# Tile-wise scratch, column-half first loads, x added by Pool in the FFN, statistics one tile ahead, FFN steps between the last tiles

**Profiler page.** One profiled execution on the slowest core, in us unless ns is written; L12 is line 12 of the kernel. 1 busy time (PEld: TensorE's weight loads), 2 busy tenths in 40 slices (PEclk: granted clock), 3 DMA queues, 4 the chain that ended last, 5 costly groups with the idle time before them and its releaser, 6 DMA issues.

```text
span 1746.1 us, 29715 instructions; the slowest of 8 cores (1722.2 to 1746.1 us)
## 1 busy us (share of the span) xinstructions
PE 1431.9 (82%) x9385; PEld 842.6 (48%) x9447; DVE 1176.9 (67%) x2038; ACT 896.6 (51%) x1256; POOL 466.8 (27%) x502
## 2 busy tenths in 40 slices
PE   0337987787877788769999999999999999999988
PEld 0113443343433344446656656555665665655553
DVE  3425556567767672677787777877778777777773
ACT  1435545347567662555555555555555555555550
POOL 2112232232232230012322322323232232232224
PEclk9767889899889998989999999999999999999999
DMA  9698999658998872200111110110111111011010
GB/s 282 131 205 163 206 208 218 154 108 196 173 183 184 189 188 55 85 13 25 38 39 47 37 61 25 61 37 25 62 37 39 48 37 61 25 62 37 25 49 37
DMA packets 99178, 168.36 MB, mean 96 GB/s; under 512 B 46400, under 2 KB 62800, under 8 KB 99024
## 3 DMA queue, kind: packets, MB, share of 16 engines
q1 hardware_dynamic: 79072, 94.13, 22.0%
q10 hardware_dynamic: 19584, 71.31, 17.2%
q0 software_dynamic: 368, 1.01, 0.3%
HBM read 123.81 MB, written 42.62 MB: 95 GB/s over the span
## 4 chain that ended last, share of the span: by engine, by line
PE 32%; DVE 24%; DMA 15%; ACT 12%; issue 11%; POOL 2%; SPq 2%; DVEq 1%; ACTq 1%; POOLq 0%
PE bk L471 8%; PE bk L484 7%; PE bk L486 6%; ACT tapA L619 5%; DVE tapA L860 5%; DVE n2T L913 4%; DMA stg<-fw1t 4%; PE bT L471 4%; DVE mx L879 4%; DVE y L864 3%; DMA scr_r<-xr 3%; DVE xn L770 3%; DMA scr_n<-xglu 2%; DMA scr_n<-nT 2%; PE bk L454 2%
## 5 line engine op out<-in xcount | busy, mean ns | idle before, releaser
L484 PE MATMUL bk<-q,n2T 128*128 128x512 fp8e4 x1024 | 388.8, 380 | 76.3 <-DVE n2T L913 76.3
L486 PE MATMUL bk<-q,n2T 128*128 128x512 fp8e4 x1024 | 389.4, 380 | 0.0
L471 PE MATMUL bk<-nTw,q 128*128 128x258 bf16 x2728 | 362.6, 275 | 11.7 <-DVE y L864 11.7
L471 PEld LDWEIGHTS bk<-nTw,q 128*128 128x128 fp8e4 x2728 | 266.5, 98 | 117.7 <-issue 17.9
L619 ACT ACTIVATE tapA<-bk,cb_c,cw_c 128x256 f32<-128x256 f32 x341 | 192.0, 564 | 223.4 <-PE bk L471 126.6
L379 POOL TENSOR_TENSOR qt<-h2a,s2b 128x1024 f32<-128x1024 f32 x64 | 150.5, 2357 | 458.9 <-ACT s2b L699 237.3
L379 POOL TENSOR_TENSOR qt<-h2b,s2b 128x1024 f32<-128x1024 f32 x64 | 151.3, 2371 | 320.9 <-DVE n2T L913 195.9
L860 DVE SCALAR_TENSOR_TENSOR tapA<-bk,cw_c,tapA 128x256 f32<-128x256 f32 x341 | 163.6, 480 | 102.6 <-ACT tapA L619 102.6
L414 PE MATMUL bk<-W1s,xnT 128*128 128x512 bf16 x526 | 217.2, 413 | 3.6 <-issue 3.3
L413 PE MATMUL bk<-W1s,xnT 128*128 128x512 bf16 x508 | 209.5, 412 | 0.1
L864 DVE SCALAR_TENSOR_TENSOR y<-bk,cw_c,tapA 128x256 f32<-128x256 f32 x341 | 165.0, 484 | 41.7 <-DVE tapA L860 14.9
(11 more groups left out here) (111 smaller groups left out, 1847.6 us busy)
## 6 DMA issues: line engine op xcount, KB each, us to landing
stg<-fw1t ACTq DMA_DIRECT2D x64, 512.0 KB, 8.7
stg<-fw2t ACTq DMA_DIRECT2D x64, 512.0 KB, 7.5
xr<-xin SPq DMA_DIRECT2D x33, 512.0 KB, 5.6
scr_r<-xr SPq DMA_DIRECT2D x32, 512.0 KB, 11.3
ro<-scr_r SPq DMA_DIRECT2D x32, 512.0 KB, 3.3
out<-ro SPq DMA_DIRECT2D x32, 512.0 KB, 2.6
nTw<-scr_n SPq DMA_DIRECT2D x16, 516.0 KB, 5.7
q<-W SPq DMA_DIRECT2D x16, 512.0 KB, 21.9
```

The costliest lines, as they stand in the source:

```text
L471: i = e.matmul(bank[:, 0:258], q1[:, kc * HID + hc * 128:kc * HID + (hc + 1) * 128], nTw[:, o:o + 258], start=(kc == 0), stop=(kc == KC - 1))
L484: e.matmul(bk[2 * s if s == 0 else 2][:, 0:512], lhs, q2[:, hc * D:hc * D + 512], start=(hc == 0), stop=(hc == HC - 1))
L486: i = e.matmul(bk[2 * s + 1 if s == 0 else 3][:, 0:512], lhs, q2[:, hc * D + 512:(hc + 1) * D], start=(hc == 0), stop=(hc == HC - 1))
```

**Starting point.**

| what | before |
|---|---|
| median of 3 runs | 1773.3 us |
| the profiled execution's own time | 1747.68 us |
| its span on the slowest core | 1746.1 us |
| spans of the 8 cores | 1722.2 to 1746.1 us |
| PE busy | 1431.9 us (82%) |
| DVE (VectorE) busy | 1176.9 us (67%) |
| ACT (ScalarE) busy | 896.6 us (51%) |
| POOL (GpSimd) busy | 466.8 us (27%) |
| DMA packets, of them under 512 B | 99,178, 46,400 |
| bytes moved by DMA | 168.36 MB |
| first gated product (DVE xglu L805) | at 124.3 us |
| first FFN matmul (PE L471) | at 707.1 us |

**Reference program.**

```python
def attn(xn):                                   # gated convolution
    a, g = split(xn @ W1 + b1, 2)               # 1024 -> 2048
    y = a * sigmoid(g)
    conv = depthwise_conv(y, softmax(conv_shared_weight), 15 taps, 'SAME')
    return conv @ W2 + b2
def ffn(xn):                                    # bit-linear, both weights ternary
    h = act_quant(xn) @ weight_quant(w1).T      # 1024 -> 4096
    h = silu(depthwise_conv(h, conv_w, 3 taps) + conv_b)
    return act_quant(h) @ weight_quant(w2).T    # 8-bit grid, scale from each token's max
xn = layernorm(x)
return x + attn(xn) + ffn(xn)
```

**Patch.** The scratch scr_n becomes one block of 128 x 1024 a tile, written in one piece; a window of it is then read by four transfers. W1 is loaded and cast in column halves (the 512 columns of gate and value that one half-tile needs), alternating between the two DMA-issuing queues and between VectorE and ScalarE. The zero fill comes from convT (contiguous), the filter is computed later, and the gated product no longer waits for either. The tile's statistics are taken one tile earlier. b2 alone is added to the W2 product, x is read again in the FFN and added by GpSimd. The last convolution is interleaved with FFN steps 0 to 5, for which PSUM banks are reassigned. LAG goes from 12 to 14, the rounding's offset from 10 to 12, buffers of x from 8 to 4, of ro from 3 to 2.

```diff
-NX = 8
+NX = 4
-LAG = 12
+LAG = 14
-RND0 = 10
+RND0 = 12
-    scr_n = ap("scr_n", [128, KC, 4112], BF16, "Internal")
+    scr_n = ap("scr_n", [NT + 1, 128, D], BF16, "Internal")
...
+    f1bank = [bk[0], bk[1], bk[2]]
+    f2bank = [(bk[3], bk[4]), (bk[5], bTf)]
...
     def sp_n(e, p):
-        e.dma_start(out=scr_n[:, :, 8 + 128 * p:8 + 128 * p + wid], in_=src[:, :, 0:wid]).then_inc(d_n[p % 2], 16)
+        e.dma_start(out=scr_n[p + 1], in_=nT[:, (p % 2) * D:(p % 2 + 1) * D]).then_inc(d_n[p % 2], 16)
     def sp_x(e, p):
         if p >= NX:
-            e.wait_ge(d_r[p % NX], 16 * (p // NX))
+            e.wait_ge(v_xn, p - NX + 1)
+    def w1_load(e, s, kc):
+        e.dma_start(out=land[s * KC + kc].rearrange("p (h c) -> p h c", h=2),
+                    in_=W1_h[kc * 128:(kc + 1) * 128, :].rearrange("p (h c) -> p h c", h=2)[:, :, s * 512:(s + 1) * 512]
+                    ).then_inc(d_w1[s][kc], 16)
     def sp_win(e, w):
-        e.dma_start(out=nw, in_=scr_n[:, :, 7 + 256 * w:7 + 256 * w + 258]).then_inc(d_nw[w % 2], 16)
+        for i in range(2):
+            e.dma_start(out=nw[:, :, 8 + 128 * i:136 + 128 * i], in_=xv(scr_n[2 * w + 1 + i])).then_inc(d_nw[w % 2], 16)
+        e.dma_start(out=nw[:, :, 0:8], in_=xv(scr_n[2 * w])[:, :, 120:128]).then_inc(d_nw[w % 2], 16)
+        e.dma_start(out=nw[:, :, 264:272], in_=xv(scr_n[2 * w + 3])[:, :, 0:8]).then_inc(d_nw[w % 2], 16)
     def sp_resid(e, t):
...
+        e.dma_start(out=xo[:, o:o + D], in_=x_h[PADL + t * 128:PADL + (t + 1) * 128, :]).then_inc(d_rl[t % 2], 16)
     def sp(e):
         sp_x(e, 0)
+        for kc in range(0, KC, 2):
+            w1_load(e, 0, kc)
         sp_x(e, 1)
+        for kc in range(0, KC, 2):
+            w1_load(e, 1, kc)
+        sp_x(e, 2)
+        e.wait_ge(p_set, 2)
+        flat = scr_T.rearrange("h c -> (h c)").rearrange("(p c) -> p c", p=128)
+        e.dma_start(out=flat[:, 0:1144], in_=zero).then_inc(d_z, 16)
+        e.dma_start(out=flat[:, 1144:2288], in_=zero).then_inc(d_z, 16)
+        e.dma_start(out=scr_n[0], in_=zero[:, 0:D]).then_inc(d_z, 16)
...
-    def pool_xb(e, p):
-        e.wait_ge(v_xn, p + 1)
-        e.tensor_tensor(xs(p), xs(p), b2b[:], Alu.add).then_inc(p_xb, 1)
+    def pool_xr(e, t):
+        e.wait_ge(d_rl[t % 2], 32 * (t // 2 + 1))
+        o = (t % 2) * D
+        e.tensor_tensor(ro[:, o:o + D], ro[:, o:o + D], xo[:, o:o + D], Alu.add).then_inc(p_xr, 1)
     def pool(e):
...
                                 Alu.mult).then_inc(p_q, 1)
+                if hq == 2:
+                    pool_xr(e, 2 * w + t)
     def pe(e):
...
+        for u in range(4):
+            pe_conv(e, 33, u)
+            pe_f1(e, u)
+        pe_w2(e, 30)
+        pe_f1(e, 4)
+        pe_f1(e, 5)
+        pe_w2(e, 31)
         for k in range(STEPS + HC + LAG):
...
-            if k < STEPS:
+            if 6 <= k < STEPS:
                 pe_f1(e, k)
     def dve_glu(e, p, s):
-        if p == 0 and s == 0:
-            e.wait_ge(d_z, 32)
-            e.wait_ge(d_t1, 16)
     def dve_r(e, t):
-        x = xs(t)
-        e.tensor_add(x[:, 0:512], bk[4][:, 0:512], x[:, 0:512]).then_inc(v_r, 1)
+        r = rt[:, (t % 2) * D:(t % 2 + 1) * D]
+        e.tensor_add(r[:, 0:512], bk[4][:, 0:512], b2b[:, 0:512]).then_inc(v_r, 1)
...
     def dve(e):
...
-            if p + 2 < NT:
-                ln_a(e, p + 2)
             if is_w2(p - 1):
                 dve_r(e, p - 4)
...
                 ln_c(e, p + 2)
             for kind, u in units[3:]:
                 dve_clip(e, kind, u)
+            if p + 3 < NT:
+                ln_a(e, p + 3)
         for k in range(STEPS + HC + LAG + 4):
             if k < STEPS:
                 dve_taps(e, k)
...
     def dve_out(e, t):
-        e.wait_ge(d_rl[t % 3], 16 * (t // 3 + 1))
+        e.wait_ge(p_xr, t + 1)
```

More of the change, by code:

```diff
@@ L37 @@
 STEPS = NW * HC
-LAG = 12
+FW = 8 + WIN + 8
+LAG = 14
 C_MX, C_S2 = 6, 8
-RND0 = 10
+RND0 = 12
 NU = 64
@@ L96, in build_nc @@
     onesb = sb("onesb", [128, 128], BF16)
+    nTw = sb("nTw", [128, 2 * KC * FW], BF16)
     ca = ExitStack()
@@ L114, in build_nc @@
     xr = sa("xr", [128, NX * D])
+    rt = sa("rt", [128, 2 * D])
     brow = sa("brow", [128, 512], BF16)
@@ L135, in build_nc @@
     qt = sf("qt", [128, 2 * D])
-    ro = sf("ro", [128, 3 * D])
+    ro = sf("ro", [128, 2 * D])
+    xo = sf("xo", [128, 2 * D])
     cf.close()
@@ L148, in build_nc @@
     land = [q1f[:, i * D:(i + 1) * D] for i in range(8)] + [q2f[:, i * D:(i + 1) * D] for i in range(8)]
[L149 to L155, removed]
+    fex = rt[:, 0:240]
+    fmx = rt[:, 240:256]
+    bcol = rt[:, 256:260]
+    b1f = rt[:, D:D + 512]
+    b1m = rt[:, D + 512:2 * D]
+    zero = convT[:, 0:1144]
+    f15 = convT[:, 1144:1144 + NH * NK]
+    f1bank = [bk[0], bk[1], bk[2]]
+    f2bank = [(bk[3], bk[4]), (bk[5], bTf)]
     d_c = sem("d_const")
@@ L161, in build_nc @@
     d_t2 = sem("d_toeplitz")
-    d_wa = [sem(f"d_W1a_{i}") for i in range(KC)]
-    d_wg = [sem(f"d_W1g_{i}") for i in range(KC)]
+    d_w1 = [[sem(f"d_W1_{s}_{i}") for i in range(KC)] for s in range(2)]
     d_w2 = [sem(f"d_W2_{i}") for i in range(KC)]
     d_x = [sem(f"d_x{i}") for i in range(NX)]
-    d_r = [sem(f"d_r{i}") for i in range(NX)]
+    d_r = [sem("d_r0"), sem("d_r1")]
     d_n = [sem("d_n0"), sem("d_n1")]
@@ L169, in build_nc @@
     d_nw = [sem("d_win0"), sem("d_win1")]
-    d_rl = [sem(f"d_resid{i}") for i in range(3)]
-    d_o = [sem(f"d_out{i}") for i in range(3)]
+    d_rl = [sem("d_resid0"), sem("d_resid1")]
+    d_o = [sem("d_out0"), sem("d_out1")]
     p_set = sem("p_memsets")
@@ L175, in build_nc @@
     p_ch = sem("p_chain")
-    p_xb = sem("p_x_plus_b2")
+    p_xr = sem("p_x_plus_attn")
     p_q = sem("p_h_scaled")
     a_exp = sem("a_exp")
-    a_wg = sem("a_W1g_cast")
+    a_w1 = sem("a_W1_cast")
     a_w2 = sem("a_W2_cast")
@@ L197, in build_nc @@
     v_br = sem("v_bias_rows")
-    v_wa = sem("v_W1a_cast")
+    v_w1 = sem("v_W1_cast")
     v_bn = sem("v_stats")
@@ L203, in build_nc @@
     v_gl = [sem("v_glu0"), sem("v_glu1")]
-    v_r = sem("v_resid")
+    v_r = sem("v_attn")
     v_cl = sem("v_w_clipped")
@@ L258, in sp_win @@
             e.wait_ge(t_f1, HC * (w - 1))
-        nw = nTw[:, (w % 2) * KC * 258:(w % 2 + 1) * KC * 258].rearrange("p (k c) -> p k c", k=KC)
-        e.dma_start(out=nw, in_=scr_n[:, :, 7 + 256 * w:7 + 256 * w + 258]).then_inc(d_nw[w % 2], 16)
-    def sp_resid(e, t):
-        if t >= 3:
-            e.wait_ge(d_o[t % 3], 16 * (t // 3))
-        e.dma_start(out=ro[:, (t % 3) * D:(t % 3 + 1) * D], in_=scr_r[t * 128:(t + 1) * 128, :]).then_inc(d_rl[t % 3], 16)
+        nw = nTw[:, (w % 2) * KC * FW:(w % 2 + 1) * KC * FW].rearrange("p (k c) -> p k c", k=KC)
@@ new lines, in sp_win @@
+        for i in range(2):
+            e.dma_start(out=nw[:, :, 8 + 128 * i:136 + 128 * i], in_=xv(scr_n[2 * w + 1 + i])).then_inc(d_nw[w % 2], 16)
+        e.dma_start(out=nw[:, :, 0:8], in_=xv(scr_n[2 * w])[:, :, 120:128]).then_inc(d_nw[w % 2], 16)
+        e.dma_start(out=nw[:, :, 264:272], in_=xv(scr_n[2 * w + 3])[:, :, 0:8]).then_inc(d_nw[w % 2], 16)
+    def sp_resid(e, t):
+        if t >= 2:
+            e.wait_ge(d_o[t % 2], 16 * (t // 2))
+        o = (t % 2) * D
+        e.dma_start(out=ro[:, o:o + D], in_=scr_r[t * 128:(t + 1) * 128, :]).then_inc(d_rl[t % 2], 16)
+        e.dma_start(out=xo[:, o:o + D], in_=x_h[PADL + t * 128:PADL + (t + 1) * 128, :]).then_inc(d_rl[t % 2], 16)
@@ L267, in sp_out @@
     def sp_out(e, t):
         e.wait_ge(v_o, 2 * t + 2)
-        e.dma_start(out=out_h[t * 128:(t + 1) * 128, :], in_=ro[:, (t % 3) * D:(t % 3 + 1) * D]).then_inc(d_o[t % 3], 16)
+        e.dma_start(out=out_h[t * 128:(t + 1) * 128, :], in_=ro[:, (t % 2) * D:(t % 2 + 1) * D]).then_inc(d_o[t % 2], 16)
     def sp(e):
         sp_x(e, 0)
+        for kc in range(0, KC, 2):
+            w1_load(e, 0, kc)
         sp_x(e, 1)
-        for kc in range(KC):
-            e.dma_start(out=land[kc], in_=W1_h[kc * 128:(kc + 1) * 128, 0:D]).then_inc(d_wa[kc], 16)
@@ new lines, in sp @@
+        flat = scr_T.rearrange("h c -> (h c)").rearrange("(p c) -> p c", p=128)
+        e.dma_start(out=flat[:, 0:1144], in_=zero).then_inc(d_z, 16)
+        e.dma_start(out=flat[:, 1144:2288], in_=zero).then_inc(d_z, 16)
+        e.dma_start(out=scr_n[0], in_=zero[:, 0:D]).then_inc(d_z, 16)
+        sp_x(e, 3)
+        for kc in range(KC):
+            if kc % 2 == 0:
+                e.wait_ge(v_w1, kc // 2 + 1)
+            else:
+                e.wait_ge(a_w1, kc // 2 + 1)
+            e.dma_start(out=land[kc], in_=W2_h[kc * 128:(kc + 1) * 128, :]).then_inc(d_w2[kc], 16)
@@ L283, in sp @@
+        e.wait_ge(d_z, 48)
         e.wait_ge(v_f, 1)
@@ L285, in sp @@
                     in_=f15.rearrange("p (h c) -> p h c", h=NH)).then_inc(d_t1, 16)
-        e.wait_ge(d_t1, 16)
[L287 to L294, removed]
-        sp_n(e, 0)
-        for p in range(0, 35):
+        sp_n(e, 0)
+        for p in range(0, 33):
```

(162 more changed lines are left out.)

35 lines of the change are left out of this document (12 added, 23 removed).

**Forecast.** The prediction took the setup's chain of waits and, in the tiles, rstd waits and DMA load as the limits; -60 - 52 - 4 + 2 = -114 us, from 1773.3 to about 1659 us, stated as 1655 us, range 1600 to 1705.

**Outcome.** New time over old: 0.8995, so faster.

The kernel after takes 1589.45 us (median of 4 runs, 1582.5 to 1591.11) against 1771.74 us before (median of 4): ratio 0.8995, interval 0.8918 to 0.9072. The forecast was 1655 us with a range from 1600 us. The profiled execution takes 1582.5 us, its slowest core 1580.7 us.

The account below looks back on a forecast made before the run.

Parts of the forecast that it names:

- the start: Setup before the first gated product: no wait for zeros or filter, x and half of W1 first; 60 us off.
- the tiles: Loop over 33 tiles, 17.5 us each: 1.6 us a tile expected off, 52 us in all.
- the transition to the FFN: Between first part and FFN: convolution and FFN steps between each other take some 4 us out.
- the larger lag: FFN: a few more steps without overlap, costing about 2 us.
- the wait for rstd: Tiles: VectorE waits 65.1 us for Pool's rstd, over 2 us a tile; statistics a tile ahead remove it.
- the thinner traffic: Tiles: DMA engines 96% busy in two stretches; 2 KB runs in place of 256 bytes thin that load.
- the chain's 86.7 us: Setup: zero fill 42.1 us, filter's store 13.8 us, first tile's store 30.8 us, then the first gated product.
- GpSimd's addition of x in the FFN: FFN: 32 additions of about 2.4 us fit, as Pool is busy 91 of 300 us and qt has two buffers.
- the strongest way to the other side: FFN: Pool's addition delays every tile's rounding, 77 us in all; only setup's 60 us come off, about 1790 us.

Follow-up runs that it names:

- The start alone: Old kernel with contiguous zero fill, W2's loads before the filter's store, later Toeplitz read, gated product not waiting for zeros and filter: 1739.31 us, ratio 0.9923.

**Why the direction was right and the size wrong.**

The forecast took 60 us off the start, 52 us off the tiles and 4 us off the transition to the FFN, added 2 us for the larger lag, and came to 1655 us (1600 to 1705); the kernel took 1589.45 us. Two terms of the sum failed: the tiles, which gave 79 to 85 us, and the lag, which with its offset gave 41 us where a loss of 2 us had been put.

The main cause of the measured outcome is the loop over tiles in the first part, which three pieces of the change shorten together: GpSimd's b2 addition is gone from it, the statistics come a tile ahead, and the quantized tile is stored in runs of 2 KB. With these three alone on the old kernel the time fell from 1754.5 to 1625.7 us, 129 of the 170 us that the whole change gave on that chip (1584.4 us). The second cause is in the FFN: the lag of 14 with the rounding's offset of 12; with 12 and 10 put back the new kernel took 1625.2 us, 41 us more. That is also the time of the old kernel with the three pieces, so the rest of the change adds up to about nothing. Between these two runs, on one chip, it brought tile 4 forward by 23 us and shortened the transition by 10 us, and it lengthened the tiles by 19 us and the FFN by 14 us (medians of the cores).

**The tiles, forecast at 52 us, measured at 79 us (medians of the cores) to 85 us (slowest cores): the term that was mis-sized, because a piece was missing.** The forecast summed the wait for rstd, which it let go whole, and the thinner traffic. The wait fell from 65.1 to 18.1 us between 150 and 780 us. GpSimd's addition was counted only where it went, in the FFN, and not where it came from. The old profile showed the price:

```profile
L821 DVE TENSOR_SCALAR stg<-stg 128x1024 f32<-128x1024 f32 x64 | 48.9, 763 | 28.7 <-ACT stg L571 25.4 <-DVE lnc L777 3.2
```

VectorE's xn (line L770, the normalising operation that waits for rstd) took 2,588 ns in the mean on 128x1024 float32 where a clip of that shape (line L821) took 763 ns, and in the old kernel's timeline a GpSimd addition of 2.35 us starts with an xn of 2.91 us. With the addition taken out of the old kernel alone xn took 813 ns. With the addition put back into the new kernel the tiles took 23 us more. The Trainium skill says under "SBUF: two separate sides" of "SBUF — State Buffer" that VectorE in a two-port mode and GpSimd hold one pair of ports in turn, each for a whole instruction; the trace agrees in so far as xn ends 0.55 us after the addition and not before it. That xn runs in such a mode no run here shows by itself.

**One part alone did not free the tiles.** The addition taken away gave 1.7%, the scratch 1.1%, the statistics 1.0%, all three 7.2%. Without the addition alone ScalarE waited 55.4 us for weights between 250 and 600 us and VectorE 60.1 us for rstd; with all three it was 7.2 and 26.0 us between 250 and 560 us. The single parts and the three ran on different chips, and the old kernel took 1726.9 us on one and 1754.5 us on the other. The ratio of the three, 0.928, is below the product of the single ones, 0.963, but from tile 4 to the last product the traces show 40, 22 and 25 us for the single parts and 97 us for the three, so how far they need one another is not shown. PE's clock goes with it: granted 0.91 in the old kernel's trace between 250 and 330 and between 400 and 500 us, 0.94 and 0.97 with the scratch alone, 1.00 and 0.99 with all three. Each is a mean between the levels of 1.2 and 2.4 GHz, and the traces in which PE waits more show the lower mean; how much of the gain is the clock was not tried by itself.

**The transfers.** That the runs of 2 KB would thin a DMA load of 96% was right (0.49 and 0.58 with the scratch alone; a tile's store landed after 5.2 us in place of 12.7 us). That the load by itself was what bound the tiles there was not: ScalarE's waits for the weights fell from 61.6 to 2.1 us and the time by 1.1%, while VectorE went on waiting for rstd (68.2 us).

**The start, forecast at 60 us.** The sum took the chain's 86.7 us as the time until the first product. That product came at 82.65 us, and it was the fourth that stood at 124.3 us. Tile 4 starts 45 us earlier, but little of that reaches the end: the three parts alone, with the old start, reach the last product at 549.3 us, the new kernel with the old lag at 545.5 us on the same chip (medians of the cores). The start alone, with W1 still loaded in whole rows, gave 0.8%. The new kernel's tiles are slower than those of the three parts alone (423.0 against 404.5 us) at a lower clock (0.95 against 0.99 between 400 and 500 us on the slowest cores); why was not tried.

**The lag, forecast as a loss of 2 us, gained 41 us together with its offset.** The forecast counted the extra steps without overlap and did not ask what PE waited for. The row stood in the old page, with 76.3 us of PE's waiting for the rounding:

```profile
L484 PE MATMUL bk<-q,n2T 128*128 128x512 fp8e4 x1024 | 388.8, 380 | 76.3 <-DVE n2T L913 76.3
```

With the old lag and offset in the new kernel the rounding follows the 1.21 us maximum on the same step of VectorE and comes late for PE, 27.2 us in 300 us; with the rounding two steps further on, at the same distance from its reader, the wait is 13.9 us; with the lag of 14 and the old offset it is gone and the kernel takes 1555.7 us. There the maximum is also back at 1.21 us from a mean of 1.69 us in the new kernel, as it no longer meets GpSimd's operations; what each of the two gives was not tried apart. Old kernel against new, the FFN as a whole took 25 us less.

**The transition**, from the last gated product to the first scale row of the FFN, gave 9 us where 4 had been forecast. GpSimd's addition of x in the FFN had been taken to fit at no cost in the sum, and priced at 77 us in the strongest way to the other side. With the old lag and offset a window took 63.2 us against 62.2 us in the old kernel, some 15 us over all windows; what of that is the addition, and what the other banks and fewer buffers, was not tried.

**What to carry to other kernels.**

Before a change moves an operation from GpSimd, look at what VectorE's operations beside it take against the same shape elsewhere in the page: a mean three times too long is a price that no wait shows. Where several waits of a loop are nearly as long as one another, single edits can look small, as the time saved runs into the next wait; test the set before a part is dropped. In a loop that is software-pipelined over engines, an offset of one or two steps is worth trying by itself: here two such numbers decided 41 us, and a setting that was not part of the change about 28 us more (16 windows of 58.7 us against 60.4 us).

**What was not expected of the hardware.**

- The running maximum, which reads two SBUF tiles, took 1.69 us in the mean of the new kernel's FFN (900 to 1200 us) against 1.21 us with the offset at 10: at some offsets it meets GpSimd's operations, at others it does not. One of 3.12 us began 0.31 us after GpSimd's addition of x (2.35 us) and ended 1.08 us after it.
- The same old kernel took 1771.7, 1726.9, 1754.5 and 1729.2 us in the four sets of runs, the new one 1589.5 and 1584.4 us in two of them (those with the two slower times of the old). So a time of the old kernel belongs beside runs of the same chip only. The windows of the FFN are much the same in the traces of the old kernel and of its variants (medians of the cores 62.1 to 62.3 us), so the first part is the likelier place of the spread; in its one trace the slowest core was granted a clock of 0.76 from 150 to 250 us, where the slowest cores of the single-part variants had 0.92 to 0.98.
